# One attention-and-feed-forward layer: the first maxima product of each slot is issued ahead of the slot's scores

## The chip, the cores and the metric

The kernel runs on one core of a Trainium2 chip. The metric is device time in microseconds (us), the median of several runs of the whole program. TensorE is called PE in the profile, VectorE is DVE, ScalarE is ACT, GpSimd is POOL and SyncE, which issues the transfers, is SP.

## What is computed

One sequence of 2048 tokens with 128 channels goes through causal attention with 16 heads of width 64 and a relative-position bias (clipped at 16), a projection, a layer norm, a gated feed-forward part whose operands are quantised to FP4 in blocks of 16, and a second layer norm. The part that the change touches is the attention:

```python
q = jnp.einsum('btc,hcd->bhtd', x, Wq)
k = jnp.einsum('btc,hcd->bhtd', x, Wk)
v = jnp.einsum('btc,hcd->bhtd', x, Wv)
scores = jnp.einsum('bhtd,bhsd->bhts', q, k) * scale + bias[None]
scores = jnp.where(causal[None, None], scores, jnp.float32(-jnp.inf))
w = jax.nn.softmax(scores, axis=-1)
out = jnp.einsum('bhts,bhsd->bhtd', w, v)
```

The softmax needs each query's largest score before its exponentials. The kernel finds it with a separate, cheaper product for the next head, while the present head is being attended to.

## The kernel before

Each engine runs its own hand-written list. The attention is 320 slots, 20 for each of the 16 heads (`NG = 20`); slot `u` is slot `s = u % 20` of head `h = u // 20`. The function `slot` writes out what each engine does in one slot, and `steps` goes through all of them. In what follows S(s) is the scores of slot s, W(s) the weighting of the values that is done in slot s, F0(s), F1(s), F2(s) the maxima products of slot s in their order, R0(s), R1(s), R2(s) the reductions that read them, and B(s) the addition of the bias in the slots that have one.

TensorE's list in a slot is:

- `scores` (lines 534 and 535): S(s), the transposed scores of up to four tiles of 128 keys by 256 queries, as up to eight matmuls, into one of two score banks (`st`). It waits until ScalarE's exponential of two slots ago has read the bank.
- `max_fill` (lines 498, 503, 508) of the slot's first item: F0(s), one product of 128 queries by up to 512 keys, without the exact low parts, for the **next** head. It goes to one half of the tile `mx` (`max_scores` in the profile). There are two halves, taken in turn, and `max_fill` waits until all items but the last one before it are reduced: `pe.wait_ge(mx_reduced, items_before(h, n) - 1)`.
- `weigh` (lines 556, 559, 561): W(s), the probabilities of four slots ago (`LAG = 4`) times the values, up to 24 short matmuls.
- at some slots one use of the bank `misc`: a projection of the next heads' queries and keys (line 472), of values (line 482), a transpose of the finished output (line 569), or the turn of the found maxima (line 517).
- `max_fill` of the slot's other items: F1(s) and F2(s).

The number of items in a slot is written down. From head 1 on, slot 2 to slot 19, then 0 and 1, take `ITEM_COUNTS = [2, 1, 2, 1, 1, 2, 2, 2, 2, 3, 2, 2, 1, 2, 2, 2, 1, 2, 2, 2]`, 36 for a head: slots 3, 5, 6, 14 and 18 have one, slot 11 has three, the other fourteen have two. Head 0, which has to do its own and the next head's, has `FIRST_COUNTS = [4, 4, 4, 0, 3, 3, 3, 4, 3]` and then mostly three. The last head has items in slots 0 and 1 alone, none after that.

VectorE's list in a slot is: B(s) (lines 618 and 621) in the eleven slots 0, 1, 2, 3, 5, 7, 8, 11, 14, 15 and 19, which waits for S(s); R0(s) (line 679); the normalisation of a finished block of outputs (lines 696 and 700) in some slots; R1(s) and R2(s); the combination of a head's maxima where its last item falls (lines 685 and 689); and the low part or the copy of what `misc` holds (lines 666, 594, 608, 604). In heads 1, 3, 7, 9, 11, 13 and 14 pieces of the weights' quantisation are added behind some slots (`quantise`, lines 1083 to 1094).

ScalarE's list is: the exponential of slot s (line 632), which waits for S(s) or for B(s); the high part of a projection (lines 577, 587); and the high part of the probabilities of the slot before (line 639). GpSimd takes the low part of those (line 660), and W comes two slots after it.

The maxima of a head go through memory: VectorE's copy (line 604), SP's write to `max_scratch`, and SP's broadcast back into `score_operands`, for which S(6) waits.

Of the kernel before, what the change touches and what calls it, by code (L numbers as in the profile page):

```python
# [116 lines left out]
def items_of(h):  # L117
    return MAX_ITEMS if h else FIRST_ITEMS


def part_ends(h):

    return (NM0, NM) if h else FIRST_ENDS
# [8 lines left out]
def items_before(h, n):  # L132

    return NM_FIRST + NM * (h - 1) + n if h else n
# [34 lines left out]
def slot_items(u, heads):  # L169

    h, s = divmod(u, NG)
    if h == 0:
        a = sum(FIRST_COUNTS[:s]) + FIRST_ENDS[0]
        return [(0, n) if n < NM_FIRST else (1, n - NM_FIRST) for n in range(a, a + FIRST_COUNTS[s])]
    head = h if s < MAX_AT else h + 1
    return [(head, n) for n in ITEMS_AT[(s - MAX_AT) % NG]] if head < heads else []
# [6 lines left out]
def bank_use(u, heads=10 ** 9):  # L183

    h, s = divmod(u, NG)
    uses = FIRST_HEAD if h == 0 else LAST_EVEN if h == H - 2 else ODD_USES if h % 2 else EVEN_USES
    kind, dh, c = uses.get(s, (None, 0, 0))
    hh = h + dh
    if kind is None or hh < 0 or hh >= heads:
        return None  # L190
    return kind, hh, c


def use_before(u, heads):

    u -= 1
    while u >= 0 and not bank_use(u, heads):
        u -= 1
    return bank_use(u, heads) if u >= 0 else LAST_FIRST_USE


def layer_kernel(nc, x, wq, wk, wv, wp, bp, rel_table, w_gate, w_up, w_down, out):
    max_dram = nc.dram_tensor("max_scratch", (2, T), F16, kind="Internal").ap()
    band_dram = nc.dram_tensor("band_scratch", (2, H, LINE), F32, kind="Internal").ap()
    with ExitStack() as ctx:
# [280 lines left out]
        def max_fill(pe, i, h, n):  # L486

            p = h % 2
            segs, _ = items_of(h)[n]
            pe.wait_ge(shuf[0 if n < NM0 else 1], 80 * (h + 1))  # L490
            if h or n >= 2:
                pe.wait_ge(mx_reduced, items_before(h, n) - 1)
            bank = mx[:, 512 * (n % 2):512 * (n % 2) + 512]
            for t, key, keys, col in segs:
                end = (t + 1) * P
                own = key <= t * P < key + keys
                beside = not own and key <= t * P - MAX_REL < key + keys
                last = pe.matmul(bank[:, col:col + keys], ma[p][:, t * P:t * P + P], sa[p][:, key:key + keys],  # L498
                                 start=True, stop=not (own or beside))
                if own:  # L500
                    a = max(key, t * P - MAX_REL) if t else 0
                    b0 = a - (t * P - MAX_REL)
                    last = pe.matmul(bank[:, col + a - key:col + end - key], idb[:],  # L503
                                     bias_max[:, bass.ds(i * 2 + h, 1), b0:BAND].rearrange("p o n -> p (o n)"),
                                     start=False, stop=True)
                if beside:
                    a = t * P - MAX_REL
                    last = pe.matmul(bank[:, col + a - key:col + keys], idb[:],
                                     bias_max[:, bass.ds(i * 2 + h, 1), 0:MAX_REL].rearrange("p o n -> p (o n)"),
                                     start=False, stop=True)  # L510
            last.then_inc(mx_filled, 1)
# [7 lines left out]
        def scores(pe, i, h, g):  # L519
            p, b = h % 2, g % 2  # L520
            c, tiles = GROUPS[g]
            if h or g >= 2:
                pe.wait_ge(exp_done, at(i, h, NG, g - 1))
            if h == 0 and g in (1, 2):
                pe.wait_ge(v_lo, 2 * g)
            if h == 0 and c >= 6:
                pe.wait_ge(mb_done[2], 16)
            else:
                pe.wait_ge(mb_done[c // 4], 16 * (h + 1))
            for j, col, w in tiles:  # L530
                q0 = 256 * c + 256 - w
                o = st[b][:, col:col + w]
                keys = slice(j * P, j * P + P)
                pe.matmul(o, sa[p][:, keys], ma[p][:, q0:q0 + w], start=True, stop=False)  # L534
                last = pe.matmul(o, sc[p][:, keys], mb[p][:, q0:q0 + w], start=False, stop=True)  # L535
            last.then_inc(st_ready, 1)

        def weigh(pe, i, h, g):

            p, b = h % 2, g % 4  # L540
            c, tiles = GROUPS[g]
            first = g == 0 or GROUPS[g - 1][0] != c
            if first:
                pe.wait_ge(v_loaded[p], i * 16 + (h // 2 + 1) * 16)
                if h or c:
                    pe.wait_ge(norm_done, at(i, h, NCH, c))
            pe.wait_ge(lo_done, at(i, h, NG, g + 1))
            start = first
            for j, col, w in tiles:
                v_hi1 = vs[p][:, j * VW:j * VW + D + 1]  # L550
                v_low = vs[p][:, j * VW + D + 1:j * VW + 2 * D + 1]
                for n in range(w // P):
                    a = n + 2 - w // P
                    o = ov[:, a * (D + 1):a * (D + 1) + D + 1]
                    end = j == 2 * c + a
                    pe.matmul(o, ph[b][:, col + P * n:col + P * n + P], v_hi1, start=start, stop=False,  # L556
                              skip_group_check=True)
                    start = False
                    pe.matmul(o, pl[b][:, col + P * n:col + P * n + P], v_hi1, start=False, stop=end,  # L559
                              skip_group_check=True)  # L560
                    last = pe.matmul(o[:, 0:D], ph[b][:, col + P * n:col + P * n + P], v_low, start=False, stop=end,  # L561
                                     skip_group_check=True)
            last.then_inc(pv_done, 1)
# [141 lines left out]
        def lagged(u, lag):  # L705
            return divmod(u - lag, NG)

        def slot(engine, eng, i, u, begin=0, end=10 ** 9):

            h, s = divmod(u, NG)  # L710
            heads = end // NG
            here = u < end
            old = lambda lag: begin <= u - lag < end
            use = bank_use(u, heads)
            items = slot_items(u, heads)
            if engine == "pe":
                if here:
                    scores(eng, i, h, s)
                for head, n in items[:1]:
                    max_fill(eng, i, head, n)  # L720
                if old(LAG):
                    weigh(eng, i, *lagged(u, LAG))
                if use:
                    misc_free(eng, i, use_before(u, heads))
                    {"proj": project, "mt": turn_max, "tr": turn_out, "v": project_v, "wt": turn_weights}[use[0]](eng, i, use[1], use[2])
                for head, n in items[1:]:
                    max_fill(eng, i, head, n)
            elif engine == "act":
                if here:
                    exps(eng, i, h, s)  # L730
                if use and use[0] in ("proj", "v", "wt"):
                    {"proj": qk_high, "v": v_high, "wt": keep_weights}[use[0]](eng, i, use[1], use[2])
                if old(HI_LAG):
                    prob_high(eng, i, *lagged(u, HI_LAG))
            elif engine == "pool":
                if old(LO_LAG):
                    prob_low(eng, i, *lagged(u, LO_LAG))
                if s == SPLIT_SLOT and h + 2 < heads:
                    split_w(eng, i, h + 2)
            elif engine == "dve":  # L740
                if here and s in BANDED:
                    add_bands(eng, i, h, s)
                for head, n in items[:1]:
                    max_reduce(eng, i, head, n)
                if old(LAG) and (u - LAG) % NG in LAST_GROUP:
                    hh, g = lagged(u, LAG)
                    normalise(eng, i, hh, LAST_GROUP.index(g))
                for head, n in items[1:]:
                    max_reduce(eng, i, head, n)
                for head, n in items:  # L750
                    if n + 1 in part_ends(head):
                        max_combine(eng, i, head, part_ends(head).index(n + 1))
                if use and use[0] != "wt":
                    {"proj": qk_low, "mt": keep_max, "tr": keep_out, "v": v_low}[use[0]](eng, i, use[1], use[2])
# [861 lines left out]
```

## Time and profile before

| what | value |
|---|---|
| time, median of 3 runs | 847.22 us (845.48 to 848.17) |
| the profiled execution's own time | 847.46 us |
| its span, first to last instruction | 845.5 us |
| mean granted TensorE clock | 0.973 of full |
| PE, matmuls | busy 779.5 us, 92% |
| PE, weight loads | busy 635.9 us, 75% |
| DVE | busy 674.6 us, 80% |
| ACT | busy 669.4 us, 79% |
| POOL | busy 648.8 us, 77% |
| DMA | 47.98 MB, mean 57 GB/s |

A matmul's row has its start and a modelled end. Matmuls overlap in the array, so the start of one to the start of the next is the time that it takes from PE, and this is shorter than the duration in its row: a score matmul of 256 columns has a duration of 0.27 us and the next one starts 0.11 us later. "Idle before" is what an engine sat idle ahead of an instruction, with the instruction that ended it.

### The profile page before, as it was taken

The page shows a single profiled execution, that of the slowest core. Times are in us where ns is not written, and L with a number is a line of the kernel's source. Part 1 is how long each engine was busy: PE and PEld are TensorE (multiplying, and loading weights), DVE is VectorE, ACT ScalarE, POOL GpSimd, SP SyncE. Part 2 cuts the span into 40 slices and gives each one's busy share as a digit, 9 for nine tenths or more (in the row PEclk, how much of TensorE's full clock was granted, in tenths as well). Part 3 has the DMA queues.
Part 4 walks back from the last instruction along what each step waited for, and adds up shares of the span by engine and source line. Part 5 has one row for each costly group of instructions (what it writes and reads, how often), then busy time and mean ns, then how long its engine had stood idle before and what let it go on. Part 6 is the DMA issues. An engine that isn't in the chain of part 4 may idle for free.

```text
span 845.5 us, 27707 instructions
## 1 busy us (share of the span) xinstructions
PE 779.5 (92%) x11092; PEld 635.9 (75%) x11092; DVE 674.6 (80%) x1558; ACT 669.4 (79%) x858; POOL 648.8 (77%) x418
## 2 busy tenths in 40 slices
PE   5579999999999999999999999999999999999875
PEld 3247677887777788778887778777887778998655
DVE  4788889878988788879887897888878886248983
ACT  3357787888888888888888888878888889877674
POOL 4327688888888898889888988798979889863441
PEclk9599999999999999999999999999999999999987
DMA  9332231304040404031312112131312120000000
GB/s 266 84 76 65 68 77 31 90 9 111 9 111 9 108 12 111 9 78 42 90 29 73 47 49 71 41 79 40 80 40 75 46 78 3 8 2 2 1 26 25
DMA packets 68681, 47.98 MB, mean 57 GB/s; under 512 B 43692, under 2 KB 54028, under 8 KB 68556
## 3 DMA queue, kind: packets, MB, share of 16 engines
q1 hardware_dynamic: 67328, 45.62, 21.0%
q8 instruction: 91, 1.49, 0.7%
q10 hardware_dynamic: 1228, 0.59, 0.2%
q14 instruction: 34, 0.28, 0.1%
HBM read 11.36 MB, written 1.15 MB: 15 GB/s over the span
## 4 chain that ended last, share of the span: by engine, by line
PE 67%; DVE 21%; DMA 5%; issue 5%; ACT 1%; SPq 1%; ACTq 0%; DVEq 0%
PE max_scores L498 11%; PE scoresT L534 10%; PE scoresT L535 10%; DVE max_parts L679 7%; PE out_acc L556 6%; PE out_acc L561 6%; PE out_acc L559 6%; PE misc L472 4%; PE max_scores L803 3%; DMA score_operands<-max_scratch 3%; DVE qk_lo L666 2%; PE misc L482 2%; PE misc L569 2%; PE max_scores L503 1%; DVE scoresT L621 1%
## 5 line engine op out<-in xcount | busy, mean ns | idle before, releaser
L660 POOL TENSOR_TENSOR probs_parts<-probs,probs_parts 128x1024 f16<-128x1024 f32 (+1 forms) x320 | 586.2, 1855 | 117.7 <-ACT probs_parts L639 116.6
L679 DVE TENSOR_REDUCE max_parts<-max_scores 128x1 f32<-128x512 f32 (+3 forms) x578 | 370.4, 653 | 62.5 <-PE max_scores L503 29.0
L632 ACT ACTIVATE probs<-scoresT 128x1024 f32<-128x1024 f32 (+1 forms) x320 | 286.2, 894 | 99.2 <-DVE scoresT L621 55.3
L639 ACT ACTIVATE probs_parts<-probs 128x1024 f16<-128x1024 f32 (+1 forms) x320 | 295.1, 922 | 0.0
L534 PE MATMUL scoresT<-score_operands 128*128 128x256 f16 (+1 forms) x1152 | 262.1, 267 | 5.5 <-DMA score_operands<-max_scratch 5.5
L535 PE MATMUL scoresT<-score_operands 128*128 128x256 f16 (+1 forms) x1152 | 255.5, 267 | 0.0
L498 PE MATMUL max_scores<-score_operands 128*128 128x512 f16 (+3 forms) x640 | 216.6, 351 | 24.7 <-DVE max_parts L679 19.2
L556 PE MATMUL out_acc<-v_head,probs_parts 128*128 128x65 f16 x2176 | 235.4, 192 | 2.0
L559 PE MATMUL out_acc<-v_head,probs_parts 128*128 128x65 f16 x2176 | 235.6, 192 | 0.0
L561 PE MATMUL out_acc<-v_head,probs_parts 128*128 128x64 f16 x2176 | 235.1, 194 | 0.0
L556 PEld LDWEIGHTS out_acc<-v_head,probs_parts 128*128 128x128 f16 x2176 | 205.4, 98 | 19.5 <-issue 7.7
L559 PEld LDWEIGHTS out_acc<-v_head,probs_parts 128*128 128x128 f16 x2176 | 204.7, 97 | 18.0 <-issue 0.5
L561 PEld LDWEIGHTS out_acc<-v_head,probs_parts 128*128 128x128 f16 x2176 | 205.0, 97 | 0.0
L534 PEld LDWEIGHTS scoresT<-score_operands 128*128 128x128 f16 x1152 | 112.5, 98 | 28.3 <-ACT probs L632 3.6
L535 PEld LDWEIGHTS scoresT<-score_operands 128*128 128x128 f16 x1152 | 112.5, 98 | 23.3
L498 PEld LDWEIGHTS max_scores<-score_operands 128*128 128x128 f16 x640 | 62.7, 98 | 54.1 <-issue 41.7
L621 DVE TENSOR_TENSOR scoresT<-scoresT,bias_keys 128x288 f32<-128x288 f32 x128 | 58.1, 454 | 3.9 <-PE scoresT L535 3.9
L503 PE MATMUL max_scores<-bias_max,idb 128*128 128x144 bf16 (+1 forms) x256 | 53.0, 227 | 0.0
L472 PE MATMUL misc<-x_parts,w_parts 128*128 128x512 f16 x180 | 49.3, 383 | 2.1 <-DVE v_then_out L594 1.3
L700 DVE SCALAR_TENSOR_TENSOR out_pair<-out_acc,scales,rden 128x128 f32<-128x128 f32 x128 | 44.9, 351 | 4.6
L618 DVE TENSOR_TENSOR scoresT<-scoresT,bias_keys 128x16 f32<-128x16 f32 x112 | 19.6, 175 | 35.8 <-PE scoresT L535 35.5
L577 ACT ACTIVATE qk_hi<-misc,scales 128x512 f16<-128x512 f32 x61 | 41.9, 686 | 5.8 <-PE misc L472 5.5
(186 smaller groups left out, 757.4 us busy)
## 6 DMA issues: line engine op xcount, KB each, us to landing
v_head<-v_then_out SPq DMA_DIRECT2D x16, 520.0 KB, 5.0
score_operands<-qk_hi SPq DMA_DIRECT2D x32, 256.0 KB, 3.3
score_operands<-qk_hi SPq DMA_DIRECT2D x64, 128.0 KB, 3.1
score_operands<-qk_lo SPq DMA_DIRECT2D x64, 128.0 KB, 2.9
score_operands<-max_scratch SPq DMA_DIRECT2D x31, 128.0 KB, 3.0
probs<-band_scratch SPq DMA_DIRECT2D x1, 1152.0 KB, 7.2
probs_parts<-band_scratch SPq DMA_DIRECT2D x1, 1152.0 KB, 11.3
x_tokens<-in_L_attn_x_dram SPq DMA_DIRECT2D x4, 256.0 KB, 4.1
```

Source lines behind the costliest of these rows:

```text
L472: last = pe.matmul(misc[:, 0:512], w16[:, p, a, :], x16[:, b, cols], start=(n == 0), stop=(n == 2))
L498: last = pe.matmul(bank[:, col:col + keys], ma[p][:, t * P:t * P + P], sa[p][:, key:key + keys], start=True, stop=not (own or beside))
L534: pe.matmul(o, sa[p][:, keys], ma[p][:, q0:q0 + w], start=True, stop=False)
L535: last = pe.matmul(o, sc[p][:, keys], mb[p][:, q0:q0 + w], start=False, stop=True)
L556: pe.matmul(o, ph[b][:, col + P * n:col + P * n + P], v_hi1, start=start, stop=False, skip_group_check=True)
L559: pe.matmul(o, pl[b][:, col + P * n:col + P * n + P], v_hi1, start=False, stop=end, skip_group_check=True)
L561: last = pe.matmul(o[:, 0:D], ph[b][:, col + P * n:col + P * n + P], v_low, start=False, stop=end, skip_group_check=True)
L621: last = v.tensor_tensor(s, s, bias.to_broadcast([P, 2, BAND]), ALU.add)
L632: act.activation(pr[:, g % NR, 0:n], st[g % 2][:, 0:n], ACT.Exp, scale=exp_scale).then_inc(exp_done, 1)
L639: act.activation(ph[g % 4][:, 0:n], pr[:, g % NR, 0:n], ACT.Copy).then_inc(hi_done, 1)
L660: pool.tensor_tensor(pl[g % 4][:, 0:n], pr[:, g % NR, 0:n], ph[g % 4][:, 0:n], ALU.subtract).then_inc(lo_done, 1)
L679: v.tensor_reduce(dst, src, AX.X, ALU.max).then_inc(mx_reduced, 1)
```

## The change

In each slot TensorE issues F0(s) ahead of S(s) instead of behind it. The lists of the other engines, the waits, the banks and the number of instructions stay.

```diff
@@ -714,10 +714,10 @@
             use = bank_use(u, heads)
             items = slot_items(u, heads)
             if engine == "pe":
+                for head, n in items[:1]:
+                    max_fill(eng, i, head, n)
                 if here:
                     scores(eng, i, h, s)
-                for head, n in items[:1]:
-                    max_fill(eng, i, head, n)
                 if old(LAG):
                     weigh(eng, i, *lagged(u, LAG))
                 if use:
```

## Rows read from the trace of the kernel before

**Rows 1.** The page: busy times, granted TensorE clock in 40 equal slices

```profile
PE 779.5 (92%) x11092; PEld 635.9 (75%) x11092; DVE 674.6 (80%) x1558; ACT 669.4 (79%) x858; POOL 648.8 (77%) x418
PEclk9599999999999999999999999999999999999987
```

**Rows 2.** Waits: engine, line, waited for: us in total, times, longest us

```profile
DVE max_parts L679 <- PE max_scores L503: 29.0, 47, 1.8
DVE max_parts L679 <- PE max_scores L498: 24.3, 57, 1.6
PE max_scores L498 <- DVE max_parts L679: 19.2, 46, 2.6
```

**Rows 3.** Stretches: length, then busy us (instructions) of PE, PEld, DVE, ACT, POOL, clock, DMA

```profile
504.00:546.00 42.00, 40.47 (x637) 33.53 (x636) 33.19 (x77) 35.97 (x46) 35.72 (x22) 1.00 0.23 61
561.00:564.00 3.00, 1.82 (x31) 1.37 (x28) 3.00 (x5) 1.25 (x2) 3.00 (x3) 1.00 0.00 0
```

**Rows 4.** Timeline of PE, S(1), F0(1), S(2): start, duration, engine, line, operation

```profile
540.13 0.27 PE L534 MATMUL scoresT<-score_operands 128*128 128x256 f16 x1
...
541.22 0.27 PE L498 MATMUL max_scores<-score_operands 128*128 128x256 f16 x1 [0.16 <-DVE max_parts L679]
...
543.18 0.27 PE L534 MATMUL scoresT<-score_operands 128*128 128x256 f16 x1
```

**Rows 5.** Timeline of DVE, slots 19 to 0

```profile
539.50 0.75 DVE L666 SCALAR_TENSOR_TENSOR qk_lo<-misc,scales,qk_hi 128x512 f16<-128x512 f32 x1
540.17 0.45 DVE L621 TENSOR_TENSOR scoresT<-scoresT,bias_keys 128x288 f32<-128x288 f32 x1
540.53 1.01 DVE L679 TENSOR_REDUCE max_parts<-max_scores 128x1 f32<-128x384 f32 x2
```

**Rows 6.** Groups of DVE by shape, 100 to 710 us: busy, mean ns, idle before

```profile
L679 DVE TENSOR_REDUCE max_parts<-max_scores 128x2 f32<-128x256 f32 x28 | 11.8, 421 | 11.2 <-PE max_scores L503 11.2
```

**Rows 7.** Timeline of DVE, slot 8: R0 and R1 in one row

```profile
556.83 1.01 DVE L679 TENSOR_REDUCE max_parts<-max_scores 128x2 f32<-128x256 f32 x2
```

**Rows 8.** Timeline of PE, slot 9: S(9), then F0(9)

```profile
556.57 0.27 PE L534 MATMUL scoresT<-score_operands 128*128 128x256 f16 x1
...
557.45 0.38 PE L498 MATMUL max_scores<-score_operands 128*128 128x512 f16 x1
```

**Rows 9.** Timeline of DVE, slot 11 (bias, then R0, R1, R2)

```profile
519.06 0.44 DVE L621 TENSOR_TENSOR scoresT<-scoresT,bias_keys 128x288 f32<-128x288 f32 x1
519.43 1.98 DVE L679 TENSOR_REDUCE max_parts<-max_scores 128x1 f32<-128x512 f32 x3
```

**Rows 10.** Timeline of PE, slot 11: F1, F2 and then S(12)

```profile
519.71 0.38 PE L498 MATMUL max_scores<-score_operands 128*128 128x512 f16 x1
520.24 0.38 PE L498 MATMUL max_scores<-score_operands 128*128 128x512 f16 x1 [0.16 <-DVE max_parts L679]
520.46 0.27 PE L534 MATMUL scoresT<-score_operands 128*128 128x256 f16 x1
```

**Rows 11.** Timeline of DVE in head 11, slots 9 and 10, with a quantisation step

```profile
560.68 1.95 DVE L1094 TENSOR_TENSOR x_channels<-x_channels 128x768 f32<-128x768 f32 x1
```

**Rows 12.** Timeline of PE, slot 11 of that head: S(11), then F0(11)

```profile
561.26 0.27 PE L534 MATMUL scoresT<-score_operands 128*128 128x256 f16 x1
...
563.37 0.38 PE L498 MATMUL max_scores<-score_operands 128*128 128x512 f16 x1 [1.18 <-DVE max_parts L679]
```

**Rows 13.** Chain of waits, broadcast of the maxima ahead of S(6): start, us, what

```profile
547.86 3.03 DMA score_operands<-max_scratch
550.89 0.14 issue
```

**Rows 14.** Timeline of DVE, head 0, slot 13: three reductions in one row

```profile
84.53 2.01 DVE L679 TENSOR_REDUCE max_parts<-max_scores 128x1 f32<-128x512 f32 x3
```

**Rows 15.** Timeline of PE, head 0: F1 and F2 of slot 13, then S(14)

```profile
84.82 0.91 PE L498 MATMUL max_scores<-score_operands 128*128 128x512 f16 x2
85.57 0.27 PE L534 MATMUL scoresT<-score_operands 128*128 128x256 f16 x1
```

## The prediction

> **What bounds the kernel now.** I began with the page's busy times [rows 1]: TensorE is busy 92% of the span and no other engine more than 80%, and its granted clock is full in nearly all slices. So the attention runs at TensorE's pace unless something makes it wait. Next came the list of waits [rows 2]. In it TensorE's one repeated wait is that of a maxima product for a reduction, 19.2 us over 46 times, and VectorE in turn waits for maxima products, 29.0 and 24.3 us (two lines). These two engines pass the two halves of one tile to and fro, so each can be held up by the other. The stretches [rows 3] show the reserve: in 42 us of steady work VectorE is busy 33.19, ScalarE 35.97 and GpSimd 35.72 us, against 40.47 of TensorE. VectorE has slack on average; the question is whether it has slack at the few places where TensorE now asks for a reduction earlier.
>
> **What the change moves.** No instruction is added or taken away, only the place of F0 against S, in the 301 of the 320 slots that have one. Within one slot this costs TensorE nothing. What counts is the distance between maxima products across the edge of two slots. Before, the last product of slot s is followed by S(s+1), which takes 0.88 us for four full tiles (S(9) at 556.57, F0(9) at 557.45 [rows 8]), and only then by F0(s+1). After, F0(s+1) follows at once. F0(s+1) may start when all items but the last are reduced: behind a slot with one item that is the last item of the slot before, long done; behind a slot with two items it is R0(s); behind a slot with three it is R1(s). And S(s+1), W(s+1) and all the rest now stand behind that wait, where before S(s+1) stood ahead of it and filled it. That is the cost. No transfer is issued by TensorE, so no queue of SP or GpSimd is passed.
>
> VectorE's list is unchanged, and there B(s) stands ahead of R0(s). B(s) needs S(s), so in a slot with a bias the early F0(s) brings R0(s) nothing: it still comes behind S(s), B(s). The prices I use are 0.22 us for one maxima product (F2 at 520.24, S(12) at 520.46 [rows 10]), 0.66 us for a reduction in a run of them (1.98 us for three [rows 9]) and 0.14 us from a releaser to the matmul that it releases (the issue time before S(6) [rows 13]).
>
> **First place, slot 0 into slot 1.** R0(0) is late for a reason that has nothing to do with the order of the maxima: it stands behind B(0), and B(0) behind the low part of the projection of slot 19 (539.50, 540.17 and 540.53 [rows 5]). So F0(1) keeps its time, 541.22, even with its wait of 0.16 us [rows 4]. Today S(1) is over by then (it starts at 540.13). After, S(1) has to follow F0(1). From F0(1) to S(2) it is 1.96 us today (541.22 to 543.18 [rows 4]); to that come S(1), three full tiles and a half one, 7/8 of 0.88 = 0.77, and F0(2), 0.22. S(2) then starts at 544.17 instead of 543.18: +1.0 us per head.
>
> **Second place, slot 8 into slot 9.** R0 and R1 of slot 8 run from 556.83 [rows 7], and one of this form takes 0.42 us [rows 6], so R0(8) ends at 557.25. F0(9) can start at 557.39 and S(9) at 557.61, where S(9) now starts at 556.57 [rows 8]: +1.04 us. Part comes back, as slot 7's second product is ready 0.2 to 0.3 us sooner and VectorE passes slot 7 that much earlier. I take +0.75.
>
> **Third place, slot 11 into slot 12.** F1, F2 and F0(12) now follow one another with two halves for three products. The three reductions begin at 519.43 behind the bias and take 1.98 us [rows 9], so R1 ends at 520.75. F0(12) can start at 520.89 and S(12) at 521.11, against 520.46 today [rows 10]: +0.65, less up to 0.1 as F1 comes sooner. I take +0.6.
>
> **The other slots behind two items.** The chain from the last scores matmul is about 0.2 us to the bias, 0.4 to 0.5 for it (0.44 [rows 9]), 0.66 for R0 and 0.14 for the release, 1.4 to 1.5 us; TensorE has 1.0 us at most of weighting and F1 to do, and 0.65 more where it also projects. So the stall is between 0 (a projection or transpose in the slot, or no bias and VectorE free) and 0.5 us. I went through the slots with the rows' durations: slots 5, 14, 16 and 17 come out at 0.1 to 0.35 each, 0.9 in all, the rest at about 0. Against it stands slot 6: S(6) waits for the broadcast of the maxima, whose landing at 550.89 [rows 13] does not depend on this order, and in half of the heads F0(6) and the lateness gathered since slot 3 disappear in that wait: -0.25 on the mean. Net +0.65.
>
> Sum per ordinary head: 1.0 + 0.75 + 0.6 + 0.65 = 3.0 us; there are 14 of them (1 to 14): 42 us. Head 15 has items in slots 0 and 1 alone and pays the first place: 1 us.
>
> **Heads with quantisation.** A piece of 1.95 us stands on VectorE ahead of R0(10) [rows 11]. F0(11) waits for it until 563.37, with S(11) done meanwhile from 561.26 [rows 12]. After, S(11) comes behind that wait: +0.7 in seven heads, 5 us. The shorter pieces behind slot 16 do the same to S(18), which I put at 0.45 in six heads, 3 us.
>
> **Head 0.** It has three or four items in 18 slots. In slot 13 the three reductions begin at 84.53 and take 2.01 us [rows 14], so the second ends at 85.87; S(14) starts at 85.57 today [rows 15] and would start at 85.87 + 0.14 + 0.22 = 86.23, +0.66. Some slots give less. 18 times 0.5 is 9 us.
>
> The sum is 42 + 1 + 8 + 9 = 60 us on the profiled execution's own 847.46 us, or 907.5. Its distance to the median of 847.22 is 0.2 us and can be left out. The waits that TensorE has today at F0 are in the positions used, so nothing is subtracted for them again. As each place was priced with the rest of the list at its old distance, I round down to **906 us** (+7%).
>
> [...] Three products in a row now share two halves of a tile, and TensorE waits at 541.22 and 563.37 for the reduction of such a half [rows 4, 12]. The Trainium skill, "Perfetto Trace Analysis", section "Matmuls", says that independent products should rotate through banks so that the emptying of one overlaps the next product. Here they do rotate, and still wait, since a reduction takes 0.66 us and a product 0.22 [rows 9, 10]; by the rule alone the new order would cost nothing, which is the fourth rival below, with its small chance. The clock is 1.00 in a stretch of 3 us that holds a wait of over a microsecond (561 to 564 [rows 3], [rows 12]). [...]
>
> **Rivals.**
> - Absorbed in part. VectorE, GpSimd and ScalarE are idle for 14 to 21% of a steady stretch [rows 3], and a late TensorE lets VectorE catch up, so that one stall spares the next. Then only the places with a fixed chain stay, the first and the third, 1.6 us per head in 14 heads, with 1 us, 5 for the quantisation and about 0 in head 0: +28, 875 us. For it: each place was priced alone. Against it: the chains in places one to three start at TensorE's own S, or at the projection, of one or two slots before, and move with it.
> - All slots stall. If every one of the 15 slots that follow two or more items pays 0.4 us or more, it is 6 us in each of 14 heads plus 9: about 940 us. Against it speak the slots with a projection, where TensorE has 0.65 us more to do.
> - Faster. F0(s) is ready when VectorE comes to it, so VectorE loses part of its 53 us of waits for products [rows 2] and is early at every later request; then TensorE's own 19.2 us of waits go [rows 2], and the time is 847.5 - 17 = about 830 us. The point that decides is whether R0(s) ends before TensorE has issued F1(s). In the nine slots without a bias this can be; in a slot with one it can't, unless W and the use of `misc` take over 1.3 us.
> - No change. The list is a cycle, and a turned cycle has the same work; if the wait falls to weight loads that run ahead anyway, the time stays at 847 us.
>
> **How the numbers follow.** The forecast, 890 to 925 us, has a chance of 0.55; absorption in part (860 to 890) 0.25; all slots 0.07; faster 0.07; no change 0.03; 0.03 are left for slower ways not named. A measurement of this kernel can tell some 0.3% (2.5 us) from no change, so: faster 0.07, same 0.03, slower 0.90. The range of 866 to 924 us leaves out the last three, the top of "all slots" and a little of the absorbed case.
>
> **What would show it.** In the profile of the changed kernel the wait of L498 for DVE L679 should grow from 19.2 to about 75 us or more, in well over 100 places, mostly in slots 1, 9, 12 and, in head 0, nearly everywhere; TensorE's busy share should fall to about 86%, the clock staying full; VectorE's waits for L498 and L503 should shrink, and its waits for S (L618, L621 behind L535) grow. S(2) should come 1.0 us later against S(0) of the same head than today. If the L498 waits grow by less than 30 us in all, the absorbed case is right; if S(12) starts at its old distance from S(11), the third place is wrong; if the clock drops in the attention, something that I left out is at work.

## The result and the profile after

| | before | after |
|---|---|---|
| time, median | 846.35 us (4 runs, 842.41 to 848.17) | 898.57 us (4 runs, 897.4 to 901.8) |
| ratio, 95% interval | | 1.0637 (1.0606 to 1.0669) |
| span of the profiled execution | 845.5 us | 895.5 us |

The change makes the kernel 6.4% slower. The page of the changed kernel, busy times and granted clock, which answers to [rows 1]:

```profile
PE 793.7 (89%) x11092; PEld 635.2 (71%) x11092; DVE 677.2 (76%) x1558; ACT 670.0 (75%) x858; POOL 650.0 (73%) x418
...
PEclk9599999999999999999999999999999999999988
```

The instructions are the same in number, and the busy times of VectorE, ScalarE and GpSimd differ by at most 2.6 us from those of before. The work is the same, the clock in the attention is full, and the span is 50 us longer. So the 50 us are waiting, though 14.2 us of it (793.7 - 779.5) are listed as busy time of TensorE: a wait is counted only from the modelled end of the matmul before. The list of waits of the changed kernel (engine, line, waited for: us in total, times, longest us), which answers to [rows 2]:

```profile
DVE scoresT L618 <- PE scoresT L535: 82.0, 87, 3.1
...
PE max_scores L498 <- DVE max_parts L679: 54.7, 89, 2.0
...
DVE max_parts L679 <- PE max_scores L498: 31.8, 52, 1.8
...
DVE max_parts L679 <- PE max_scores L503: 8.9, 23, 0.6
```

TensorE now waits 54.7 us instead of 19.2 for reductions. VectorE waits less for maxima products (31.8 + 8.9 = 40.7 us, before 24.3 + 29.0 = 53.3), and far more for scores: its wait at L618 for L535 is 82.0 us, where the trace of before has this line:

```profile
DVE scoresT L618 <- PE scoresT L535: 35.5, 42, 2.9
```

VectorE gained 13 us at one place and lost 47 us at another. Since B(s) stands ahead of R0(s) in its list, the early product is of no use to it in a slot with a bias.

**The first place.** The same two slots as in [rows 4], TensorE's timeline of the changed kernel, S(19), S(0), F0(1), S(1), S(2):

```profile
573.88 0.27 PE L534 MATMUL scoresT<-score_operands 128*128 128x256 f16 x1
...
576.35 0.27 PE L534 MATMUL scoresT<-score_operands 128*128 128x256 f16 x1
...
578.68 0.27 PE L498 MATMUL max_scores<-score_operands 128*128 128x256 f16 x1 [0.87 <-DVE max_parts L679]
...
579.02 0.27 PE L534 MATMUL scoresT<-score_operands 128*128 128x256 f16 x1
...
581.69 0.27 PE L534 MATMUL scoresT<-score_operands 128*128 128x256 f16 x1
```

and S(19) of before, the start of the same stretch:

```profile
536.42 0.27 PE L534 MATMUL scoresT<-score_operands 128*128 128x256 f16 x1
```

From S(19) to F0(1) it is 578.68 - 573.88 = 4.80 us now and 541.22 - 536.42 = 4.80 us before [rows 4]. The product starts exactly where it did; only S(1), which used to run in that time, now follows it. S(2) comes 581.69 - 573.88 = 7.81 us after S(19), before 543.18 - 536.42 = 6.76: +1.05 us. VectorE's timeline of the changed kernel shows the chain that keeps F0(1) where it was, which answers to [rows 5]:

```profile
576.96 0.75 DVE L666 SCALAR_TENSOR_TENSOR qk_lo<-misc,scales,qk_hi 128x512 f16<-128x512 f32 x1
577.63 0.46 DVE L621 TENSOR_TENSOR scoresT<-scoresT,bias_keys 128x288 f32<-128x288 f32 x1
577.99 1.01 DVE L679 TENSOR_REDUCE max_parts<-max_scores 128x1 f32<-128x384 f32 x2
```

**The second place.** TensorE, S(8), F1(8), F0(9), S(9) of the changed kernel, head 11:

```profile
593.13 0.27 PE L534 MATMUL scoresT<-score_operands 128*128 128x256 f16 x1
...
594.55 0.39 PE L498 MATMUL max_scores<-score_operands 128*128 128x512 f16 x1 [0.17 <-DMA score_operands<-qk_lo]
595.24 0.38 PE L498 MATMUL max_scores<-score_operands 128*128 128x512 f16 x1 [0.31 <-DVE max_parts L679]
595.48 0.27 PE L534 MATMUL scoresT<-score_operands 128*128 128x256 f16 x1
```

S(8) to S(9) is 2.35 us; before it was 556.57 [rows 8] less S(8) at 555.06, 1.51 us: +0.84. VectorE beside it: the copy of the transposed output of slot 7, B(8), then R0 and R1 of slot 8 in one row. F0(9) waits for this R0.

```profile
593.72 0.68 DVE L608 COPY v_then_out<-misc 128x512 f32<-128x512 f32 x1
594.32 0.46 DVE L621 TENSOR_TENSOR scoresT<-scoresT,bias_keys 128x288 f32<-128x288 f32 x1
594.68 1.01 DVE L679 TENSOR_REDUCE max_parts<-max_scores 128x2 f32<-128x256 f32 x2
```

**The third place.** TensorE, F1(11), F2(11), F0(12), S(12) of the changed kernel, which answers to [rows 10]:

```profile
555.78 0.38 PE L498 MATMUL max_scores<-score_operands 128*128 128x512 f16 x1
556.52 0.38 PE L498 MATMUL max_scores<-score_operands 128*128 128x512 f16 x1 [0.36 <-DVE max_parts L679]
557.12 0.38 PE L498 MATMUL max_scores<-score_operands 128*128 128x512 f16 x1 [0.22 <-DVE max_parts L679]
557.39 0.27 PE L534 MATMUL scoresT<-score_operands 128*128 128x256 f16 x1
```

and VectorE beside it: the three reductions of slot 11 and the first of slot 12 in one row, without a gap.

```profile
555.69 2.59 DVE L679 TENSOR_REDUCE max_parts<-max_scores 128x1 f32<-128x512 f32 x4
```

Four reductions in 2.59 us are 0.65 us each, three products alone take 0.22 us each, so a run of products goes at the pace of the reductions. From F1(11) to S(12) it is 1.61 us, before 520.46 - 519.71 = 0.75 us [rows 10].

**Where the 50 us are.** I took the start of S(s) in every slot from both traces. Heads 1 to 14 are together 46.7 us longer, head 0 is 5.4 us longer, and the rest of the program 2 us shorter. In what follows, "by the starts of S" means such differences between two traces, summed over heads 1 to 14.

### The profile page after: what moved, and what is told of

It is laid out like the page before. It is cut to its first block, busy times and chain, and to the rows that moved or that the text cites. A ratio compares the mean times of both kernels' runs of the same rounds, so it can differ in the third digit from the quotient of the medians.

```text
span 895.5 us, 27707 instructions
## 1 busy us (share of the span) xinstructions
PE 793.7 (89%) x11092; PEld 635.2 (71%) x11092; DVE 677.2 (76%) x1558; ACT 670.0 (75%) x858; POOL 650.0 (73%) x418
## 4 chain that ended last, share of the span: by engine, by line
PE 64%; DVE 24%; DMA 4%; issue 4%; SPq 2%; ACT 1%; ACTq 0%; DVEq 0%
PE max_scores L498 11%; PE scoresT L534 11%; PE scoresT L535 11%; DVE max_parts L679 10%; PE out_acc L556 5%; PE out_acc L561 5%; PE out_acc L559 5%; PE misc L472 3%; PE max_scores L803 2%; DMA score_operands<-qk_lo 2%; DVE qk_lo L666 2%; PE misc L482 2%; DVE scoresT L621 2%; PE misc L569 1%; PE max_scores L503 1%
## 5 line engine op out<-in xcount | busy, mean ns | idle before, releaser
L679 DVE TENSOR_REDUCE max_parts<-max_scores 128x1 f32<-128x512 f32 (+3 forms) x578 | 369.6, 653 | 49.5 <-PE max_scores L498 31.8
L498 PE MATMUL max_scores<-score_operands 128*128 128x512 f16 (+3 forms) x640 | 203.2, 350 | 68.2 <-DVE max_parts L679 54.7
L535 PE MATMUL scoresT<-score_operands 128*128 128x256 f16 (+1 forms) x1152 | 255.0, 267 | 0.0
L535 PEld LDWEIGHTS scoresT<-score_operands 128*128 128x128 f16 x1152 | 112.4, 98 | 22.4 <-issue 0.3
L618 DVE TENSOR_TENSOR scoresT<-scoresT,bias_keys 128x16 f32<-128x16 f32 x112 | 20.3, 181 | 82.8 <-PE scoresT L535 82.0
L666 DVE SCALAR_TENSOR_TENSOR qk_lo<-misc,scales,qk_hi 128x512 f16<-128x512 f32 x61 | 45.4, 745 | 0.2 <-issue 0.2
```

The lines of the kernel that those rows point to most:

```text
L679: v.tensor_reduce(dst, src, AX.X, ALU.max).then_inc(mx_reduced, 1)
```

## Experiments

The theory: a wait at F0 now holds back S, W and all else on TensorE, where before S stood ahead of the wait and filled it; the loss comes where the reduction is late, so it sits in certain slots. The first rival: what costs is that scores, biases and exponentials come later, whatever the reductions do. The experiments ran on three chips. Each time below stands beside runs of the kernel before on the same chip, and between chips it is the ratios to it that are compared.

**1. F0 ahead of S only where its reduction is long done.**

```diff
             if engine == "pe":
+                ahead = u > 0 and len(slot_items(u - 1, heads)) < 2
+                for head, n in items[:1] if ahead else ():
+                    max_fill(eng, i, head, n)
                 if here:
                     scores(eng, i, h, s)
-                for head, n in items[:1]:
+                for head, n in () if ahead else items[:1]:
                     max_fill(eng, i, head, n)
```

> F0 goes ahead of S only in slots that follow a slot with at most one maxima product (slots 4, 6, 7, 15 and 19 of each head), where its reduction is long done. Waiting theory: TensorE waits nowhere more than before, so the time is that of before, 845 to 849 us. Rival, that the later scores themselves cost (bias and exponential come 0.22 us later on their engines): the loss goes by the number of moved slots, 5 of 20, about a quarter of 52 us, so 857 to 861 us.

Measured: 846.06 us beside 843.54, ratio 1.0026 (1.0008 to 1.0045), about 2 us. The rival's 857 us would be a ratio of 1.016 and lies outside. TensorE's wait for reductions is that of before:

```profile
PE max_scores L498 <- DVE max_parts L679: 20.1, 47, 2.1
```

So a moved product costs next to nothing where it finds its half of the tile free.

**2 and 3. The three named places alone, and all the others of heads 1 to 15.** The same edit with another condition.

```diff
+                ahead = h > 0 and s in (1, 9, 12)
```

> F0 goes ahead of S only in slots 1, 9 and 12 of heads 1 to 15. Waiting theory, from the rows of before: 0.77 us at slot 1 (all of S(1) falls behind the wait for R0(0)), 0.82 at slot 9, 0.43 at slot 12, 2.0 us per head in 14 heads and 0.8 in the last: +29 us, 873 to 878 us. Rival, loss by the number of moved slots (3 of 20): +8 us, 855 us.

```diff
+                ahead = h > 0 and s not in (1, 9, 12)
```

> F0 goes ahead of S in all slots of heads 1 to 15 but 1, 9 and 12; head 0 keeps the old order. Waiting theory: of the 52 us of the whole change 29 belong to the three places and 5 to head 0, which leaves +18 us, 862 to 867 us. If the places help each other (a stall in one spares the next), the two parts sum to more than the whole and this one gives +22 us or more. Rival by number of slots: +40 us, 887 us.

Measured: 870.05 us, ratio 1.0313 (1.0275 to 1.035), for the three places, and 871.13 us, ratio 1.0317 (1.0279 to 1.0356), for the others. The three places cost 26.5 us against 29 expected, with 3 of 20 slots: the number of moved slots is not what counts. The others cost 27.6 us and not 18, as the expectation had it (22 or more) for stalls that spare each other. The two parts and head 0 (run 12 below) add to 3.1 + 3.2 + 0.9 = 7.2%, more than the 6.4% of the whole, so some of the stalls spare each other, about 0.8% or 7 us. The intervals of the runs leave this difference loose; by the starts of S the two parts are 24.3 and 27.7 us, 52.0 together, against 46.7 for the whole change, so 5 us are spared there.

**4. VectorE takes R0 ahead of the bias.** With F0 ahead of S, R0 could run beside S.

```diff
             elif engine == "dve":
-                if here and s in BANDED:
-                    add_bands(eng, i, h, s)
                 for head, n in items[:1]:
                     max_reduce(eng, i, head, n)
+                if here and s in BANDED:
+                    add_bands(eng, i, h, s)
```

> The changed order on TensorE, and on VectorE R0 ahead of the bias B. Waiting theory: F0 is done before S begins, so R0 (0.66 us) runs beside S (0.88 us) and the request F0 of the next slot finds it done; behind the three-product slot and in head 0 the waits stay (0.6 us in 14 heads, 5 us), and about half of slot 1's. The time falls from 898 to between 840 and 862 us, and TensorE's wait for L679 falls from 54.7 to below 30 us. Rival, that bias and exponential are late: the bias now comes later still, by up to 0.66 us, and the time is 900 us or more.

Measured: 893.11 us, ratio 1.0591 (1.0557 to 1.0625). Neither the 840 to 862 of my expectation nor the rival's 900. The interval overlaps that of the changed kernel (1.0606 to 1.0669), so hardly a gain is shown. The wait did not fall:

```profile
PE max_scores L498 <- DVE max_parts L679: 55.8, 82, 2.0
```

VectorE's timeline of this run at slot 0 shows why for the first place:

```profile
570.33 0.75 DVE L666 SCALAR_TENSOR_TENSOR qk_lo<-misc,scales,qk_hi 128x512 f16<-128x512 f32 x1 [0.21 <-ACT qk_hi L577]
571.00 0.55 DVE L679 TENSOR_REDUCE max_parts<-max_scores 128x1 f32<-128x384 f32 x1
571.46 0.45 DVE L621 TENSOR_TENSOR scoresT<-scoresT,bias_keys 128x288 f32<-128x288 f32 x1
```

and TensorE's at S(19) and at F0(1) of the same run:

```profile
567.25 0.27 PE L534 MATMUL scoresT<-score_operands 128*128 128x256 f16 x1
...
571.69 0.27 PE L498 MATMUL max_scores<-score_operands 128*128 128x256 f16 x1 [0.78 <-DVE max_parts L679]
```

R0(0) does come ahead of the bias now, but it still stands behind the low part of the projection, and that waits for ScalarE's high part. The low part starts 570.33 - 567.25 = 3.08 us behind S(19), as it does in the changed kernel (576.96 - 573.88) and before (539.50 [rows 5] less 536.42). So nothing in front of it moved, and only the bias is gone from the chain: F0(1) starts 571.69 - 567.25 = 4.44 us behind S(19), where it was 4.80, and still waits. The bias was only the last link. This called for a run that moves R0 past the other link too.

**5. The same order on VectorE with the order of before on TensorE.** A price for late biases and exponentials, with no product moved; the edit is that of run 4 alone.

> The order of before on TensorE, and on VectorE R0 ahead of B. Now R0 waits for F0, which stands behind S, so the bias and with it the exponential come about 0.8 us later in eleven slots of each head, while no product moves. This prices a late exponential by itself. Waiting theory: the scores are needed four slots later, so it costs little, up to 8 us (844 to 854), most of it through the projections' high part that ScalarE does behind the exponential. Rival: it costs as much as the change did, 870 us or more.

Measured: 860.52 us beside 845.3, ratio 1.0163 (1.0111 to 1.0215), 14 us. More than the 8 us I had allowed, and less than the rival's 25. Late exponentials are not free. TensorE's timeline of this run, W in slot 9:

```profile
569.97 0.20 PE L556 MATMUL out_acc<-v_head,probs_parts 128*128 128x65 f16 x1 [0.64 <-POOL probs_parts L660]
```

and in its list of waits:

```profile
PE out_acc L556 <- POOL probs_parts L660: 6.4, 12, 0.8
```

The weighting waits for GpSimd's low part of the probabilities, in twelve places. Among the matmuls of the kernel before and of the changed one no such wait is listed. These 6.4 us are under half of the 14; another part is F0(1), which comes 552.58 - 551.18 = 1.40 us after S(1) in this run and 541.22 - 540.13 = 1.09 before [rows 4], 0.3 us in each head. By the starts of S heads 1 to 14 are 14.9 us longer; 8.0 of it lie between S(9) and S(10), where that W stands, and 4.2 between S(1) and S(2). The causes of the remaining 2.7 us are open. GpSimd is busy 35.72 us of 42 [rows 3], and the way from S(s) over bias, exponential, high part and low part to W four slots later has less slack than its length suggests. In the changed kernel the bias keeps its place behind S, and S is at most 0.22 us later by the move alone, and this wait does not appear.

**6. R0 ahead of both: of the low part of the slot before and of the bias.** The changed order on TensorE.

```diff
             elif engine == "dve":
-                if here and s in BANDED:
-                    add_bands(eng, i, h, s)
                 for head, n in items[:1]:
                     max_reduce(eng, i, head, n)
+                low_part(eng, i, u - 1, heads)
+                if here and s in BANDED:
+                    add_bands(eng, i, h, s)
...
-                if use and use[0] != "wt":
-                    {"proj": qk_low, "mt": keep_max, "tr": keep_out, "v": v_low}[use[0]](eng, i, use[1], use[2])
+                if u == end - 1:
+                    low_part(eng, i, u, heads)
```

> The changed order on TensorE; on VectorE R0(s) stands ahead of the low part or copy that belongs to slot s-1 and ahead of B(s). With R0 ahead of B alone the time was 893 us, as R0(0) still started behind the low part of slot 19's projection. Waiting theory, second form (what holds F0(1) and F0(9) is that low part or copy, which itself waits for ScalarE or TensorE): the waits at slots 1 and 9 vanish, 1.0 and 0.4 us per head more than in that run, and the time is 862 to 875 us. Rival, that late biases and exponentials cost: they come later still, 893 us or more.

Measured: 879.99 us, ratio 1.0408 (1.0366 to 1.0451), 2.3 points below the changed kernel. TensorE's waits in this run:

```profile
PE max_scores L498 <- DVE max_parts L679: 33.3, 49, 1.9
PE max_scores L498 <- DMA score_operands<-qk_lo: 15.2, 11, 6.6
```

and its timeline at F0(1) and F0(2), head 11:

```profile
564.53 0.27 PE L498 MATMUL max_scores<-score_operands 128*128 128x256 f16 x1
...
568.84 0.39 PE L498 MATMUL max_scores<-score_operands 128*128 128x512 f16 x1 [1.42 <-DMA score_operands<-qk_lo]
```

F0(1) waits no more, and the total wait for reductions fell from 54.7 to 33.3 us. By the starts of S the second place fell with it: S(8) to S(9) is 1.9 us longer than before in the 14 heads, where the change alone costs 10.6. Runs 4 and 6 differ only in the low part or copy that stands ahead of the reduction on VectorE, and with it gone from there the first place, S(19) to S(2), costs 4.4 us in the 14 heads instead of 15.3. R0 ahead of the low part but behind the bias was not run. But the time is 5 us above the expected 862 to 875. A new wait took part of the gain: the low part, now later, feeds SP's transfer of the next head's operands, and F0(2), the first product for that head, stands in front of S(2) and waits for it. One of the eleven waits, 6.6 us, lies ahead of the attention; the other ten are 8.6 us. In the changed kernel the same line reads 8.9 us in seven places, 5.5 of them ahead of the attention, so 3.4 us.

**7 and 8. No slot with three products,** in the changed order and in that of before.

```diff
-ITEM_COUNTS = [2, 1, 2, 1, 1, 2, 2, 2, 2, 3, 2, 2, 1, 2, 2, 2, 1, 2, 2, 2]
+ITEM_COUNTS = [2, 1, 2, 1, 1, 2, 2, 2, 2, 2, 2, 2, 2, 2, 2, 2, 1, 2, 2, 2]
```

> The changed order, with one maxima product of slot 11 moved to slot 14, so that from head 1 on no slot has three. Waiting theory: the 0.6 us that S(12) lost goes away in 14 heads, 8 us, and slot 15 pays at most 0.2 us for now following two products: 888 to 893 us. If three products in a row are not a cause, 898 us.

> The order of before, with the same product moved from slot 11 to slot 14. Control: there S(12) hides the reduction, so this is worth the 0.16 us of F2's wait per head at most: 842 to 846 us beside a before of 844 to 847.

Measured: 895.0 us beside 845.3 (ratio 1.0574, 1.052 to 1.0627) in the changed order, and 841.83 us (0.9957, 0.993 to 0.9984) in that of before. The first is above the 888 to 893 that I expected, the second just below 842 to 846. In the changed order the stretch from S(11) to S(12) is 10.4 us shorter in heads 1 to 14, but S(14) to S(15) is 5.5 us longer, as slot 15 now follows two products as well. The ratio fell by 0.6 points, with intervals that overlap.

The 10.4 us do not confirm that three products on two halves are what S(12) waits for. In the order of before the same move shortens the same stretch by 7.0 us, in part because the product's own 0.22 us are gone from it. In the changed order F0(12) still waits, in head 10:

```profile
553.00 0.38 PE L498 MATMUL max_scores<-score_operands 128*128 128x512 f16 x1 [0.36 <-DVE max_parts L679]
```

S(11) starts at 550.75 and S(12) at 553.21, 2.46 us apart; in the order of before, with the same two products in slot 11, they start at 516.63 and 518.57, 1.94 us apart. So with two products the place costs 0.52 us, and with three it cost 0.64. Most of it is the way from S(11) over the bias and R0(11) to F0(12); the third product adds 0.12 us. In the order of before the move is worth 3.5 us over the whole kernel, a little more than the wait of F2 that I had counted.

**9 and 10. The quantisation pieces behind slots after which no fresh reduction is asked for,** in the changed order and in that of before.

```diff
-QUANT_AT = {(1, 9): 0, (1, 12): 1, (1, 13): 2, (1, 16): 3, (1, 17): 4, (3, 9): 5, (3, 12): 6, (3, 13): 7, (3, 16): 8, (3, 17): 9,
-            (7, 9): 10, (7, 16): 11, (9, 9): 12, (9, 16): 13, (11, 9): 14, (11, 16): 15, (13, 9): 16, (13, 12): 17, (13, 16): 18,
-            (14, 9): 19}
+QUANT_AT = {(1, 5): 0, (1, 6): 1, (1, 14): 2, (1, 18): 3, (3, 5): 4, (3, 6): 5, (3, 14): 6, (3, 18): 7, (5, 5): 8, (5, 6): 9,
+            (7, 5): 10, (7, 14): 11, (9, 5): 12, (9, 14): 13, (11, 5): 14, (11, 14): 15, (13, 5): 16, (13, 6): 17, (13, 14): 18,
+            (13, 18): 19}
```

> The changed order, with the twenty quantisation pieces of VectorE moved from behind slots 9, 12, 13, 16 and 17 to behind slots 5, 6, 14 and 18, after which TensorE asks for no fresh reduction. Waiting theory: the piece no longer stands ahead of a reduction that F0(11), F0(14) or F0(18) waits for. The 8 us that the change cost there go, and about 5 us of waits that the order of before has too: 883 to 888 us, beside 898 for the change alone. Rival, that the pieces load VectorE wherever they stand: within 2 us of 898.

> The order of before with the same move of the quantisation pieces: control for the run before. Only the waits at F0(11) and F0(14) of some heads can go, 4.1 and 2.5 us in the trace of before: 839 to 843 us. The distance between the two orders, 52 us with the pieces at their old places, should be 43 to 46 us here.

Measured: 886.97 us (ratio 1.0509, 1.0485 to 1.0532) and 836.88 us (0.9914, 0.9891 to 0.9938), beside 843.57. The first lies in the expected range, the second 2 us below it. The pieces do hurt by where they stand, in both orders: 11 us and 7 us. But the distance between the two orders is 50.1 us, not the 43 to 46 I expected, so the quantisation is only 2 to 4 us of what the change costs: 52.2 - 50.1 us by the medians, 3.6 by the starts of S (46.7 - 43.1). S(10) to S(12), which takes in the waits at slots 11 and 12, is 13.7 us longer with the pieces at their old places and 12.0 without, so the pieces account for 1.7 us there. The two halves of this stretch mislead when taken apart. The change costs 9.0 us from S(10) to S(11) and 4.7 from S(11) to S(12) with the pieces at their old places, and 1.7 and 10.3 without, because the wait at F0(11), 1.18 us in [rows 12], stood behind S(11) in the order of before and stands ahead of it in the changed one.

**11. Both side changes in the order of before.**

> The order of before with both side changes: the product of slot 11 moved to slot 14, and the quantisation pieces behind slots 5, 6, 14 and 18. If they relieve different waits the gains add, 3 and 5 us: 836 to 841 us, faster than both kernels of the comparison.

Measured: 833.58 us beside 843.57, ratio 0.9877 (0.9855 to 0.9899), the fastest kernel here, 1.2% below before. TensorE's wait for reductions:

```profile
PE max_scores L498 <- DVE max_parts L679: 9.4, 28, 1.0
```

9.4 us instead of 19.2. The two gains of 0.4 and 0.9% add, within their intervals; the time is 2 us below the expected 836 to 841, in part because the kernel before was itself 1.7 us faster beside this run than beside run 8.

**12. Head 0 alone.**

```diff
+                ahead = h == 0
```

> F0 goes ahead of S in head 0 alone, where 18 slots have three or four products. Prediction's term: 9 us. From the two traces: 5 us, as the first 19 slots of head 0 took 5.4 us longer. So 849 to 852 us; 854 or more if the term stands and the two traces mislead.

Measured: 851.35 us, ratio 1.0088 (1.0059 to 1.0117), 7.4 us. The interval holds both the 5 of the two traces and the 9 of my term; in the profile of this run head 0 is 4.9 us longer than in that of before.

## Why the prediction was right, and where it was off

The forecast was 906 us with a range of 866 to 924; measured were 898.57. The mechanism is the one that was forecast: a wait for a late reduction that now stands ahead of S. The faster case and no change are ruled out by the time. The absorbed case (860 to 890 us) is ruled out by the time and by the second place and the other slots, which it took to be free and which cost 0.76 and 0.5 us per head. The terms of the ordinary heads came out near their size, those for the quantisation and for head 0 were too large, and of the third place the reason was right only in part. Point by point:

- **What is late next.** "F0(1) keeps its time, even with its wait": 4.80 us behind S(19) in both traces. Run 6 shows the link that holds it: with R0 moved past the low part the wait is gone. Run 4 shows that the bias, which I had named beside it, is only 0.36 us of the delay.
- **First place, +1.0 us per head:** 1.05 us in the head shown and 1.09 on the mean of heads 1 to 14, S(19) to S(2).
- **Second place, +0.75:** 0.84 in the head shown, 0.76 on the mean of heads 1 to 14. **Third place, +0.6:** 0.64 in the head shown, 520.46 - 517.98 = 2.48 us from S(11) to S(12) before and 557.39 - 554.27 = 3.12 after. Run 2 confirms the three places together, 26.5 us. Of the third the size was right and the reason only in part: run 7 leaves 0.52 of the 0.64 with two products in slot 11, so the wait is that for R0 behind the bias, which the prediction had priced for "the other slots", and not mainly that of three products on two halves.
- **The other slots, +0.65:** about 0.5 per head by the starts of S. Slots 5, 14, 16 and 17 were to cost 0.1 to 0.35 each: in head 2 the stretches that end at their S are 0.06, 0.15, 0.17 and 0.26 us longer. Slot 6 was to give back 0.25: S(5) to S(6) is 0.36 us shorter on the mean.
- **Sum over heads 1 to 14:** 42 us and 8 for the quantisation were forecast, 50; measured 46.7. With the pieces out of the way (runs 9 and 10) it is 43.1 for the 42. The term that was too large is the quantisation's: 2 to 4 us instead of 8. At S(10) to S(12) the pieces cost 1.7 us and not 5. S(17) to S(18) is 1.0 us longer and not 3. The sum left out S(13) to S(15), where the pieces behind slots 12 and 13 cost 0.9 us in each of heads 1, 3 and 13.
- **Head 0, 9 us:** 5.4 us in the trace of after, 4.9 in that of run 12. Eighteen times 0.5 took the same stall for every slot; those slots also wait for one another. That they spare each other is a reading and not shown: which ones do was not tried.
- **Head 15, 1 us:** the trace shows none.
- **The signs in the profile.** The clock stayed full, VectorE's waits turned from products to scores, as said. TensorE's wait for L679 was to be 75 us or more in over 100 places and is 54.7 in 89, and its busy share 89% and not 86%. It grew by 35.5 us, not far above the 30 us below which the prediction would have taken the absorbed case as right; the sign was set too high. A wait is listed only beyond the modelled end of the last matmul, 0.38 us behind the start of a product, whereas TensorE could issue after 0.22. From F1(11) at 555.78 to F2(11) at 556.52 it is 0.74 us, of which the list has 0.36. So of this stall 0.16 us is counted as busy. Over the whole program TensorE's busy time grew by 14.2 us with the same matmuls, and its idle time by the other 35.8. Also, "S(2) 1.0 us later against S(0)" was put down wrongly: S(0) itself is late, 576.35 - 573.88 = 2.47 us behind S(19) against 2.19 before, and against S(0) it is only 5.34 - 4.57 = 0.77 us.
- **The range** reached down to a case that needed the stalls to spare each other by half. Runs 2, 3 and 12 show how much they do: 0.8 of 7.2 points.

The Trainium skill, "Perfetto Trace Analysis", section "Matmuls", asks for rotation through banks so that emptying overlaps the next product. Here the products rotate, and the waits at 556.52 and 557.12 stand all the same: emptying (0.65 us) is three times as long as the product (0.22 us) and begins only behind the bias, and the scores between two products were what made the rotation work.

The granted clock is 1.00 from 43 to 800 us of the changed kernel, over more than 80 waits of up to 2.0 us for reductions. The Trainium skill, "TensorE: Matmul & The Clock Gate", section "Loop structure matters more than you think", gives as its bad case a long DMA wait between every matmul, after which the matmul runs cold, at the lower clock. The waits here are short and come between runs of matmuls, so they do not test that case.

## What to carry to other kernels

On an engine that works its list in order, put ahead of each wait the work that needs no wait: what stands between two users of a small ring of buffers is what hides the emptying of the ring. When an instruction is moved ahead, ask in each slot what the other engine has in front of the thing that releases it, not only how long that thing takes. And be wary of adding up places that were each priced with the rest of the list at its old distance: of the 10 us between 60 forecast and 50 in the trace, about 4 are the quantisation's and 4 head 0's, the two terms that took one stall and multiplied it.

## What I had not expected of the hardware

- Moving only VectorE's reductions in front of its biases, with no more work, cost 1.6%, and in part it showed on TensorE as a wait for GpSimd, two engines further on (run 5: 0.64 us at 569.97, 6.4 us in all). At those places the four slots of lag were used up.
- Long VectorE instructions are worth placing. Twenty quantisation pieces, one of them 1.95 us long [rows 11], gave back 7 us in the order of before by standing behind slots 5, 6, 14 and 18, some of them in other heads (run 10), with nothing taken out.
